# A flag branch placed ahead of the last store on the queue engine, and the flag read ahead of the last gated sum on VectorE

## The chip, the cores and the metric

The kernel runs on 8 cores of one Trainium2 chip, as one program that each core executes on its own eighth of the rows. The cores don't exchange data. A core has five engines with instruction streams of their own: TensorE (PE), VectorE (DVE), ScalarE (ACT), GpSimd (POOL) and SyncE (SP), which here only issues DMAs. They order their work by semaphores. The metric is the device time of the slowest core in microseconds.

## The reference

One graph attention layer over 8192 nodes with 128 features, with a residual and a layer norm. `adj` is a dense 8192 x 8192 matrix of 0 and 1.

```python
h = x @ W
e = leaky_relu((h @ a[:128])[:, None] + (h @ a[128:])[None, :], 0.2)
valid = (adj > 0) & (h.sum(axis=1) != 0)[None, :]
att = where(valid, softmax(where(valid, e, -1e9), axis=1), 0)
L, top = valid.sum(axis=1), att.max(axis=1)
attention = where(att >= 1e-4, att, 0) * L[:, None]
attention = where((top > 1e-4)[:, None], attention, 0)
out = layernorm(x + elu(h + attention @ h))
```

## The kernel before

Each core owns 1024 rows, cut into three chunks of 384, 384 and 256 rows (`WIDTHS`). For a chunk the kernel walks the 8192 neighbours in 64 tiles of 128. It doesn't take an exponential for each edge: the weight of an edge factors into a part of the row and a part of the neighbour, and which branch of the leaky ReLU holds is decided by a maximum. DVE makes the weights, PE and ACT the row statistics, DVE and POOL drop what lies under the threshold, and PE multiplies 64 tiles into one accumulator for a chunk (line 1256). All this is written out as five instruction streams, one for each engine, and nothing schedules them: what stands in a stream runs in that order.

That factoring holds while the neighbours' scores don't spread too far. So DVE computes one integer, `flag`, early in the run (lines 795 and 798), and four engines (SP, ACT, DVE, PE) branch on it at the very end of their streams: each waits for the semaphore `span_link`, loads the flag from on-chip memory into a register of its sequencer (`TENSOR_LOAD`, line 310), and compares and branches (`COMPARE_BRANCH`, line 310). Where the flag is 0, as with these inputs, the branch is taken to the block that ends the program, past the code of a second, plain way of computing everything. That code stays unused but lies in the stream: some 207 instructions on SP and far more on DVE and PE.

The end of a run looks like this. PE finishes the third chunk, ACT copies it out (`out_copy`, line 646), PE turns it over (`turn_out`, line 1264), DVE applies the gate (`gated(2)`, line 890), then the negatives, ELU, moments and the normalising (lines 899 to 943), with two short steps of ACT between them. The last of these raises `out_ready` to 8. SP waits for it, issues the third store (line 440), waits until all three stores have landed (`out_stored`), then reads the flag and branches. After that all engines meet in the block's closing barrier: each of SP, ACT, DVE and PE executes a `DRAIN` (line 97) that adds one to a semaphore, POOL waits for four of these, and releases all of them (`EVENT_SEMAPHORE`, line 97). This is the end of the span.

The first two stores are issued when chunks 0 and 1 are normalised, which DVE does in the middle of chunk 2 (`REST_AT`).

Of the kernel before, what the change touches and what calls it, by code (L numbers as in the profile page):

```python
# [13 lines left out]
def factored_attention(nc, flag, xT, x_own, adjT, W, a, out):  # L14
# [20 lines left out]
    NC = len(WIDTHS)  # L35
    R = sum(WIDTHS)
    NR = R // P
# [59 lines left out]
    with ctx:  # L97
# [3 lines left out]
        def sem(name):  # L101
            return nc.alloc_semaphore(name)
# [94 lines left out]
        span_link = sem("span_link")  # L197
# [53 lines left out]
        scale_ready = sem("scale_ready")  # L251
        out_ready = sem("out_ready")
        out_stored = sem("out_stored")


        x_again = sem("x_again")
# [47 lines left out]
        def plain_weights(c, j):  # L304
            return q_sb[:, j * WIDTHS[c]:(j + 1) * WIDTHS[c]]

        def if_too_spread(eng):

            eng.wait_ge(span_link, 2)
            return eng.If(eng.value_load(flag[0:1, 0:1]) > 0)  # L310

        def unit_of(c, j):
            return UNIT0[c] + j // UT[c]
# [96 lines left out]
        def rows(tensor, c):  # L410
            return tensor[:, TILE0[c]:TILE0[c] + NRC[c]]
# [16 lines left out]
        @block.sync  # L428
        def _(sp):
            sp.dma_start(W_sb[:, :], W).then_inc(weights_loaded, 16)  # L430
            sp.dma_start(a3[:, 0:1], a[0:F, :]).then_inc(weights_loaded, 16)
            sp.dma_start(a3[:, 1:2], a[F:2 * F, :]).then_inc(weights_loaded, 16)
            for s in range(NX):
                sp.dma_start(xT_sb[:, s * XC:(s + 1) * XC], xT[s]).then_inc(x_loaded[s], 16)  # L434

            sp.wait_ge(mm_done, (NC - 1) * NT)
            sp.dma_start(x_res, x_own).then_inc(x_res_loaded, 16)
            for c in range(NC):
                sp.wait_ge(out_ready, TILE0[c] + NRC[c])
                sp.dma_start(rows(out, c), rows(o_sb, c)).then_inc(out_stored, 16)  # L440
            sp.wait_ge(out_stored, 16 * NC)
            with if_too_spread(sp):
                for s in range(NX):
                    sp.dma_start(xT_sb[:, s * XC:(s + 1) * XC], xT[s]).then_inc(x_again, 16)

                sp.wait_ge(h_again, NH)
                for m, (c, i) in enumerate(again):
                    if m >= 2:

                        sp.wait_ge(adj_seen, (m - 1) * PT)  # L450
                    at = i * PT % UT[c] * WIDTHS[c]
                    sp.dma_start(plain_adj(m, c), adjT[c][i * PT // UT[c]][:, at:at + PT * WIDTHS[c]])\
                      .then_inc(adj_again[m % 2], 16)
                    if m + 1 == len(again) or again[m + 1][0] != c:

                        sp.wait_ge(mm_done, (NC + c + 1) * NT)
                        sp.dma_start(x_res, x_own).then_inc(x_res_loaded, 16)
                        sp.wait_ge(out_ready, NR + TILE0[c] + NRC[c])
                        sp.dma_start(rows(out, c), rows(o_sb, c)).then_inc(out_stored, 16)
                        sp.wait_ge(out_stored, 16 * (NC + c + 1))  # L460

        @block.gpsimd
        def _(pool):
# [259 lines left out]
        def _(dve):  # L723
# [215 lines left out]
            def normalised(c, turn=0):  # L939
                newton(c, turn)  # L940
                dve.wait_ge(scale_ready, turn * NC + c + 1)
                for r in range(TILE0[c], TILE0[c] + NRC[c]):
                    nc.vector.tensor_scalar(o_sb[:, r, :], h_own[:, r, :], mean_var[:, r, 0:1],
                                            root[:, 5, r:r + 1], ALU.subtract, ALU.mult)\
                      .then_inc(out_ready, 1)
# [10 lines left out]
            for c in range(NC):  # L956
                for j in range(NT):
                    for g in range(ahead, weights_until(c, j - 1)):
                        masks_ahead(g // NT, g % NT)
                        weights(g // NT, g % NT)  # L960
                        if g == NT + SUMS_AFTER - 1:
                            row_sums(0)
                        if g == NT + ODD_AFTER[0] - 1:
                            odd_tau(0)
                    ahead = weights_until(c, j - 1)
                    if not is_pools(c, j):
                        kept(c, j)
                    if c + 1 < NC and j == sums_at[c]:
                        row_sums(c + 1)
                    if c + 1 < NC and j == ODD_AFTER[c + 1]:  # L970
                        odd_tau(c + 1)
                    if j == 1:
                        row_gate(c)
                    for done in range(NC - 1):
                        if (c, j) == GATED_AT[done]:
                            gated(done)
                        if c == NC - 1:
                            if j == REST_AT["negatives"][done]:
                                negatives(done)
                            if j == REST_AT["elu"][done]:  # L980
                                elu(done)
                            if j == REST_AT["moments"][done]:
                                moments(done)
                            if j == REST_AT["normalised"][done]:
                                normalised(done)
            gated(2)
            negatives(2)
            elu(2)
# [3 lines left out]
            def plain_start():  # L992

                nc.vector.tensor_scalar(d_low[:, :], valid[:, :], -1.0, BIG, ALU.add, ALU.mult)\
                  .then_inc(lowered, 1)
                dve.wait_ge(lowered, 1)
                nc.vector.tensor_tensor(d_low[:, :], d_low[:, :], d_col, ALU.add).then_inc(lowered, 1)
                dve.wait_ge(out_stored, 16 * NC)
                for g in range(NH):
                    dve.wait_ge(h_again, g + 1)  # L1000
                    group = h_ps[g % NHB][:, :].rearrange("p (t f) -> p t f", f=F)
                    if (g + 1) * HB <= NR:
                        nc.vector.tensor_copy(h_own[:, g * HB:(g + 1) * HB, :], group)
                    nc.vector.tensor_copy(hD[:, g * HB:(g + 1) * HB, :], group).then_inc(h_kept, 1)
                dve.wait_ge(s_again, 2)
                for half in range(2):
                    nc.vector.tensor_copy(rho_row[:, half * 512:(half + 1) * 512], s_ps[half][:, :])\
                      .then_inc(s_kept, 1)
                dve.wait_ge(s_kept, 2)
                dve.wait_ge(lowered, 2)  # L1010
# [73 lines left out]
                dve.wait_ge(kept_link, n + 1)  # L1084
                nc.vector.tensor_tensor(place, place, tau_row[:, 0, 0:w], ALU.mult).then_inc(kept_ready, 1)

            with if_too_spread(dve):
                plain_start()
                for c in range(NC):
                    row_tops_again(c)  # L1090
                    dve.wait_ge(shift_spread, c + 1)

                    dve.wait_ge(out_stored, 16 * (NC + c))
                    for j in range(NT):
                        plain_tile(c, j)
                    plain_gate(c)
                    dve.wait_ge(least_kept_spread, c + 1)
                    dve.wait_ge(adj_seen, 2 * (c + 1) * NT)
                    for j in range(NT):
                        plain_kept(c, j)  # L1100
                    gated(c, 1)
                    negatives(c, 1)
                    elu(c, 1)
                    moments(c, 1)
                    normalised(c, 1)

        @block.tensor
        def _(pe):
# [191 lines left out]
                last.then_inc(done, 1)  # L1300

            def plain_start():
                pe.wait_ge(out_stored, 16 * NC)
                pe.wait_ge(x_again, 16 * NX)
                for g in range(NH):
                    if g >= NHB:
                        pe.wait_ge(h_kept, g + 1 - NHB)
                    for t in range(HB):
                        j = g * HB + t
                        last = nc.tensor.matmul(h_ps[g % NHB][:, t * F:(t + 1) * F],  # L1310
                                                xT_sb[:, j * P:(j + 1) * P], W_sb[:, :],
                                                start=True, stop=True)
                    last.then_inc(h_again, 1)
                for half in range(2):
                    for i in range(512 // P):
                        r = half * 512 // P + i
                        last = nc.tensor.transpose(s_ps[half][:, i * P:(i + 1) * P],
                                                   cols[:, r, 0:1].broadcast_to([P, P]), ident[:, :])
                    last.then_inc(s_again, 1)
                pe.wait_ge(h_kept, NH)  # L1320
                pe.wait_ge(s_kept, 2)
# [81 lines left out]
```

## Time and profile before

| | |
|---|---|
| median of 3 runs | 235.47 us (235.1 to 236.1) |
| the profiled execution's own time | 234.52 us |
| its span, first to last instruction, slowest core (core 0) | 232.6 us |
| spans of the eight cores | 227.8 to 232.6 us |
| TensorE busy | 198.1 us (85%) |
| VectorE busy | 186.5 us (80%) |
| ScalarE busy | 154.5 us (66%) |
| GpSimd busy | 140.3 us (60%) |

The profile is one execution, with the page made from the slowest core. Busy time counts only work of the engines themselves: waits, branches, loads of a register and the issue of DMAs belong to an engine's sequencer and are shown with a q behind its name (SPq, DVEq). The time of the execution is 1.9 us more than its span, 234.52 less 232.6: what lies before the first and after the last instruction of the program. A time that is quoted for one execution is read against 234.52 us, not against the median.

### The profile page before, as it was taken

Reading aid. Unit: us, or ns where it says so; the run is one execution under the profiler, and the core shown is the slowest. Engines: PE = TensorE matmul, PEld = TensorE weight load, DVE = VectorE, ACT = ScalarE, POOL = GpSimd, SP = SyncE. Lnnn points to the kernel's source line nnn. Section 1 sums busy time; section 2 is a strip of 40 time slices with the busy share of each in tenths; the row PEclk is TensorE's granted clock in tenths of the full one; section 3 lists DMA queues with packets and bytes.
Section 4 is the critical chain, followed back from the end, with each engine's and each line's share of the span. In section 5 each row is a group of like instructions: output and inputs, shape, how many; then the busy total and the mean of one; then the engine's idle time right before and its main releaser. Section 6 shows DMA issues by size and latency. Waiting matters only on the chain.

```text
span 232.6 us, 4612 instructions; the slowest of 8 cores (227.8 to 232.6 us)
## 1 busy us (share of the span) xinstructions
PE 198.1 (85%) x1623; PEld 129.7 (56%) x1623; DVE 186.5 (80%) x423; ACT 154.5 (66%) x318; POOL 140.3 (60%) x198
## 2 busy tenths in 40 slices
PE   7687519989996679999999998999999999999900
PEld 6013419856633545655656664655566668888800
DVE  2003969999994869998999989999999579999560
ACT  2021959885557779899999968979999627800020
POOL 1025844999893439879998854859878457900000
PEclk9799956979997557999999999999999999999965
DMA  3999999968759963765573445554700002000100
GB/s 64 313 308 149 161 159 150 142 115 138 128 81 166 160 112 43 135 125 97 100 135 48 85 82 96 90 93 63 117 4 1 0 4 90 0 0 4 67 8 28
DMA packets 6799, 22.47 MB, mean 97 GB/s; under 512 B 1008, under 2 KB 1520, under 8 KB 6768
## 3 DMA queue, kind: packets, MB, share of 16 engines
q0 software_dynamic: 4608, 16.78, 44.4%
q1 hardware_dynamic: 2160, 5.31, 7.3%
q8 instruction: 15, 0.25, 0.4%
q14 instruction: 16, 0.13, 0.2%
HBM read 38.34 MB, written 0.52 MB: 167 GB/s over the span
## 4 chain that ended last, share of the span: by engine, by line
PE 63%; DMA 10%; POOL 8%; DVE 6%; issue 4%; ACT 4%; SPq 2%; DVEq 0%; ACTq 0%
PE acc_ps L1256 46%; DMA mask<-in_adjT 6%; DMA q_sb<-in_xT 5%; PE stat_ps L1201 4%; PE stat_ps L1209 4%; PE acc_ps L1135 4%; ACT branch L631 3%; PE tau_ps L1216 2%; POOL mask L470 2%; DVE q_sb L839 2%; POOL hD L508 2%; POOL q_sb L530 2%; DVE q_sb L850 1%; POOL q_sb L526 1%; SPq L434 1%
## 5 line engine op out<-in xcount | busy, mean ns | idle before, releaser
L1256 PE MATMUL acc_ps<-q_sb,hD 128*128 128x384 f32 (+1 forms) x384 | 123.3, 468 | 2.8 <-DVE q_sb L850 2.1
L631 ACT ACTIVATE branch<-q_sb,b_steep 128x384 bf16<-128x384 f32 (+1 forms) x178 | 94.5, 567 | 20.0 <-DVE q_sb L839 9.9
L839 DVE SCALAR_TENSOR_TENSOR q_sb<-rho_ps,b_col,mask 128x384 f32<-128x384 f32 (+1 forms) x186 | 95.8, 560 | 1.8 <-PE acc_ps L1256 1.3
L517 POOL TENSOR_TENSOR q_sb<-q_sb,above 128x384 f32<-128x384 f32 (+1 forms) x90 | 79.9, 902 | 25.8 <-ACT above L670 24.4
L1256 PEld LDWEIGHTS acc_ps<-q_sb,hD 128*128 128x128 f32 x384 | 70.2, 192 | 36.4 <-POOL q_sb L517 7.8
L670 ACT ACTIVATE above<-tau_row,E_steep 128x384 bf16<-128x384 f32 (+1 forms) x90 | 51.8, 584 | 1.3 <-POOL q_sb L517 0.4
L1201 PEld LDWEIGHTS stat_ps<-mask_parts,mask 128*128 128x128 bf16 x512 | 29.2, 98 | 34.5 <-issue 18.5
L1201 PE MATMUL stat_ps<-mask_parts,mask 128*128 128x7 bf16 (+1 forms) x512 | 32.2, 168 | 14.2 <-DVE branch_parts L789 7.6
L850 DVE SCALAR_TENSOR_TENSOR q_sb<-tau_ps,E_even,q_sb 128x256 f32<-128x256 f32 (+1 forms) x72 | 34.2, 517 | 3.7 <-ACT tau_row L639 3.7
L470 POOL DMA_DIRECT2D mask<-in_adjT x32 | 22.5, 713 | 23.0 <-DMA q_sb<-in_xT 14.8
L1209 PE MATMUL stat_ps<-branch_parts,branch 128*128 128x6 bf16 x470 | 29.1, 166 | 0.0
L1209 PEld LDWEIGHTS stat_ps<-branch_parts,branch 128*128 128x128 bf16 x470 | 23.7, 97 | 0.0
L727 DVE TENSOR_SCALAR mask<-mask 128x3072 bf16<-128x3072 bf16 (+2 forms) x18 | 17.3, 961 | 3.6 <-DMA mask<-in_adjT 3.6
L850 DVE SCALAR_TENSOR_TENSOR q_sb<-rho_ps,E_even,q_sb 128x384 f32<-128x384 f32 x30 | 17.7, 607 | 0.0
L508 POOL TENSOR_TENSOR hD<-hD,D_sb 128x512 f32<-128x512 f32 x14 | 15.1, 1091 | 0.1
L1135 PE MATMUL acc_ps<-W_sb,q_sb 128*128 128x128 f32 x88 | 14.7, 322 | 0.0
L807 DVE TENSOR_SCALAR mask<-mask 128x3072 bf16<-128x3072 bf16 x7 | 11.8, 1680 | 2.2 <-DMA mask<-in_adjT 2.2
L1135 PEld LDWEIGHTS acc_ps<-W_sb,q_sb 128*128 128x128 f32 x88 | 12.7, 224 | 1.3 <-issue 1.3
L740 DVE COPY cols<-stat_ps 128x12 f32<-128x12 f32 x8 | 0.8, 163 | 14.7 <-PE stat_ps L1150 14.7
L1216 PE MATMUL tau_ps<-q_sb,D_sb 128*1 128x384 f32 x28 | 11.9, 508 | 0.0
L1162 PE MATMUL acc_ps<-q_sb,Wa 128*3 128x512 f32 x24 | 7.3, 732 | 3.1 <-DMA q_sb<-in_xT 3.1
L646 ACT COPY oT<-acc_ps 128x384 f32<-128x384 f32 (+1 forms) x3 | 1.3, 437 | 11.1 <-PE acc_ps L1256 11.1
(125 smaller groups left out, 112.3 us busy)
## 6 DMA issues: line engine op xcount, KB each, us to landing
mask<-in_adjT POOLq DMA_DIRECT2D x16, 384.0 KB, 7.2
mask<-in_adjT POOLq DMA_DIRECT2D x8, 768.0 KB, 8.2
q_sb<-in_xT SPq DMA_DIRECT2D x8, 512.0 KB, 9.7
mask<-in_adjT POOLq DMA_DIRECT2D x8, 512.0 KB, 6.0
q_sb<-in_x_own SPq DMA_DIRECT2D x1, 512.0 KB, 3.4
out_dram<-q_sb SPq DMA_DIRECT2D x2, 192.0 KB, 2.3
out_dram<-q_sb SPq DMA_DIRECT2D x1, 128.0 KB, 2.5
W_sb<-in_W SPq DMA_DIRECT2D x1, 64.0 KB, 2.0
```

The lines of the kernel that those rows point to most:

```text
L470: pool.dma_start(mask_unit(n), adjT[c][n - UNIT0[c]]).then_inc(adj_loaded[slot(n)], 16)
L508: nc.gpsimd.tensor_tensor(hD[:, tiles, :], source[:, tiles, :], D_sb[:, tiles, :].broadcast_to([P, HB, F]), ALU.mult)\
L517: nc.gpsimd.tensor_tensor(place, place, above[:, m % NB, 0:WIDTHS[c]], ALU.mult)\
L631: nc.scalar.activation(branch[:, n % NV, 0:WIDTHS[c]], weights_of(c, j)[0], ACT.Sigmoid, bias=b_steep[:, j:j + 1], scale=STEEP).then_inc(b ...
L670: nc.scalar.activation(above[:, m % NB, 0:WIDTHS[c]], tau_row[:, c % 2, 0:WIDTHS[c]], ACT.Sigmoid, bias=E_steep[:, j:j + 1], scale=-STEEPER)\
L727: nc.vector.tensor_scalar(mask_unit(n), mask_unit(n), 0.0, None, ALU.is_gt)\
L839: nc.vector.scalar_tensor_tensor(out=place, in0=rho_ps[c % 2][:, 0:WIDTHS[c]], scalar=b_col[:, j:j + 1], in1=mask_of(c, j), op0=ALU.max, o ...
L850: nc.vector.scalar_tensor_tensor(out=place, in0=tau_ps[c % 2][:, 0:WIDTHS[c]], scalar=E_even[:, j:j + 1], in1=place, op0=ALU.is_le, op1=AL ...
L1135: last = nc.tensor.matmul(h_ps[g % NHB][:, t * F:(t + 1) * F], xT_sb[:, j * P:(j + 1) * P], W_sb[:, :], start=True, stop=True)
L1201: last = nc.tensor.matmul(stat[:, SK * i:SK * i + (1 if direct else 7)], m[:, i * P:(i + 1) * P], mask_parts[:, j, 0:1 if direct else 7], ...
L1209: last = nc.tensor.matmul(stat[:, SK * i + 1:SK * i + 7], branch[:, at, i * P:(i + 1) * P], branch_parts[:, j, :], start=False, stop=(j == ...
L1256: nc.tensor.matmul(acc_ps[c % 2][:, 0:WIDTHS[c]], hD[:, j, :], weights_of(c, j)[0], start=(j == 0), stop=(j == NT - 1)).then_inc(mm_done, 1)
```

## The change

On SP, the branch on the flag now stands behind the second store and ahead of the third. The third store is common to both paths: its wait for `out_ready`, its issue, and the waits for the stores stand behind the conditional block. It has a semaphore of its own, `last_stored`. On DVE, the flag is loaded ahead of `gated(2)`, and only the comparison and the branch are left behind `normalised(2)`. The rest of the diff renumbers the waits of the unused plain path.

```diff
--- before.py
+++ after.py
@@ -251,6 +251,7 @@
         scale_ready = sem("scale_ready")
         out_ready = sem("out_ready")
         out_stored = sem("out_stored")
+        last_stored = sem("last_stored")
 
 
         x_again = sem("x_again")
@@ -304,10 +305,14 @@
         def plain_weights(c, j):
             return q_sb[:, j * WIDTHS[c]:(j + 1) * WIDTHS[c]]
 
+        def too_wide(eng):
+
+            eng.wait_ge(span_link, 2)
+            return eng.value_load(flag[0:1, 0:1])
+
         def if_too_spread(eng):
 
-            eng.wait_ge(span_link, 2)
-            return eng.If(eng.value_load(flag[0:1, 0:1]) > 0)
+            return eng.If(too_wide(eng) > 0)
 
         def unit_of(c, j):
             return UNIT0[c] + j // UT[c]
@@ -435,11 +440,13 @@
 
             sp.wait_ge(mm_done, (NC - 1) * NT)
             sp.dma_start(x_res, x_own).then_inc(x_res_loaded, 16)
-            for c in range(NC):
+            for c in range(NC - 1):
                 sp.wait_ge(out_ready, TILE0[c] + NRC[c])
                 sp.dma_start(rows(out, c), rows(o_sb, c)).then_inc(out_stored, 16)
-            sp.wait_ge(out_stored, 16 * NC)
+
             with if_too_spread(sp):
+                sp.wait_ge(out_ready, NR)
+                sp.wait_ge(out_stored, 16 * (NC - 1))
                 for s in range(NX):
                     sp.dma_start(xT_sb[:, s * XC:(s + 1) * XC], xT[s]).then_inc(x_again, 16)
 
@@ -456,8 +463,14 @@
                         sp.wait_ge(mm_done, (NC + c + 1) * NT)
                         sp.dma_start(x_res, x_own).then_inc(x_res_loaded, 16)
                         sp.wait_ge(out_ready, NR + TILE0[c] + NRC[c])
-                        sp.dma_start(rows(out, c), rows(o_sb, c)).then_inc(out_stored, 16)
-                        sp.wait_ge(out_stored, 16 * (NC + c + 1))
+                        if c + 1 < NC:
+                            sp.dma_start(rows(out, c), rows(o_sb, c)).then_inc(out_stored, 16)
+                            sp.wait_ge(out_stored, 16 * (NC + c))
+
+            sp.wait_ge(out_ready, NR)
+            sp.dma_start(rows(out, NC - 1), rows(o_sb, NC - 1)).then_inc(last_stored, 16)
+            sp.wait_ge(out_stored, 16 * (NC - 1))
+            sp.wait_ge(last_stored, 16)
 
         @block.gpsimd
         def _(pool):
@@ -983,6 +996,7 @@
                                 moments(done)
                             if j == REST_AT["normalised"][done]:
                                 normalised(done)
+            too_spread_for_dve = too_wide(dve)
             gated(2)
             negatives(2)
             elu(2)
@@ -995,7 +1009,7 @@
                   .then_inc(lowered, 1)
                 dve.wait_ge(lowered, 1)
                 nc.vector.tensor_tensor(d_low[:, :], d_low[:, :], d_col, ALU.add).then_inc(lowered, 1)
-                dve.wait_ge(out_stored, 16 * NC)
+                dve.wait_ge(out_stored, 16 * (NC - 1))
                 for g in range(NH):
                     dve.wait_ge(h_again, g + 1)
                     group = h_ps[g % NHB][:, :].rearrange("p (t f) -> p t f", f=F)
@@ -1084,13 +1098,13 @@
                 dve.wait_ge(kept_link, n + 1)
                 nc.vector.tensor_tensor(place, place, tau_row[:, 0, 0:w], ALU.mult).then_inc(kept_ready, 1)
 
-            with if_too_spread(dve):
+            with dve.If(too_spread_for_dve > 0):
                 plain_start()
                 for c in range(NC):
                     row_tops_again(c)
                     dve.wait_ge(shift_spread, c + 1)
 
-                    dve.wait_ge(out_stored, 16 * (NC + c))
+                    dve.wait_ge(out_stored, 16 * (NC - 1 + c))
                     for j in range(NT):
                         plain_tile(c, j)
                     plain_gate(c)
@@ -1300,7 +1314,7 @@
                 last.then_inc(done, 1)
 
             def plain_start():
-                pe.wait_ge(out_stored, 16 * NC)
+                pe.wait_ge(out_ready, NR)
                 pe.wait_ge(x_again, 16 * NX)
                 for g in range(NH):
                     if g >= NHB:
```

SP's stream behind the first two stores, before. `L310` is the load of the flag and the branch, and what follows up to the last row is the unused path:

```order
L440 DMA out_dram<-q_sb 128x384 [waits out_ready] x2
L440 DMA out_dram<-q_sb 128x256 [waits out_ready]
L310 TENSOR_LOAD flag [waits span_link,out_stored]
L310 COMPARE_AND_BRANCH
L444 DMA q_sb<-in_xT 128x1024 x8
L452 DMA q_sb<-in_adjT 128x768 [waits h_again]
```

The same place now, and the end of SP's stream, with the 207 instructions of the unused path between them cut out but for the first and the last ones:

```order
L445 DMA out_dram<-q_sb 128x384 [waits out_ready] x2
L311 TENSOR_LOAD flag [waits span_link]
L315 COMPARE_AND_BRANCH
L451 DMA q_sb<-in_xT 128x1024 [waits out_stored,out_ready]
L451 DMA q_sb<-in_xT 128x1024 x7
...
L447 UNCONDITIONAL_BRANCH [waits out_ready]
L471 DMA out_dram<-q_sb 128x256 [waits out_ready]
L97 UNCONDITIONAL_BRANCH [waits last_stored,out_stored]
```

The load and the branch have moved ahead of the 256-wide store. The last row is new on the path that is taken: an unconditional jump to the closing block, which carries the wait for the stores. Before, the taken branch itself led to the closing block. In SP's stream nothing else stands between this jump and its target.

DVE's stream from the last `kept` tiles (line 850) to the first instruction of the unused path, before:

```order
L850 SCALAR_TENSOR_TENSOR q_sb<-tau_ps,E_even,q_sb 128x256 [waits q_done] x3
L890 SCALAR_TENSOR_TENSOR h_own<-o_ps,gate,h_own 128x128 [waits o_turned,gate_ready]
...
L943 TENSOR_SCALAR q_sb<-h_own,mean_var,root 128x128
L310 TENSOR_LOAD flag [waits span_link]
L310 COMPARE_AND_BRANCH
L994 TENSOR_SCALAR d_low<-valid 128x64
```

and now:

```order
L863 SCALAR_TENSOR_TENSOR q_sb<-tau_ps,E_even,q_sb 128x256 [waits q_done] x3
L311 TENSOR_LOAD flag [waits span_link]
L903 SCALAR_TENSOR_TENSOR h_own<-o_ps,gate,h_own 128x128 [waits o_turned,gate_ready]
...
L956 TENSOR_SCALAR q_sb<-h_own,mean_var,root 128x128
L1101 COMPARE_AND_BRANCH
L1008 TENSOR_SCALAR d_low<-valid 128x64
```

Only the load has moved, from behind the last normalising instruction to ahead of the first gated one.

## Rows read from the trace of the kernel before

**Rows 1.** Spans and granted clock of the cores.

```profile
core 0: 232.6 us, clock 0.907
core 3: 227.8 us, clock 0.933
core 4: 232.0 us, clock 0.914
core 7: 232.2 us, clock 0.905
```

**Rows 2.** Timeline, 216 to 233 us: start, length, engine, line; idle before in brackets.

```profile
217.22 1.26 DVE L850 SCALAR_TENSOR_TENSOR q_sb<-tau_ps,E_even,q_sb 128x256 f32<-128x256 f32 x3
217.34 0.34 SPq L440 DMA_DIRECT2D out_dram<-q_sb  x1
...
221.88 0.61 DVE L890 SCALAR_TENSOR_TENSOR h_own<-o_ps,gate,h_own 128x128 f32<-128x128 f32 x2 [3.40 <-PE o_ps L1264]
...
226.11 0.60 DVE L943 TENSOR_SCALAR q_sb<-h_own,mean_var,root 128x128 f32<-128x128 f32 x2
226.74 0.33 SPq L440 DMA_DIRECT2D out_dram<-q_sb  x1
```

**Rows 3.** Line 310: count, duration ns min/median/max, first and last start us.

```profile
L310 PEldq COMPARE_BRANCH  x1: 3376/3376/3376, 221.9 to 221.9; - x1
L310 ACTq COMPARE_BRANCH  x1: 45/45/45, 225.8 to 225.8; - x1
L310 DVEq TENSOR_LOAD <-flag x1: 536/536/536, 226.1 to 226.1; - x1
L310 DVEq COMPARE_BRANCH  x1: 72/72/72, 226.7 to 226.7; - x1
L310 SPq TENSOR_LOAD <-flag x1: 456/456/456, 229.3 to 229.3; - x1
L310 SPq COMPARE_BRANCH  x1: 45/45/45, 229.8 to 229.8; - x1
```

**Rows 4.** Line 97, the closing barrier, in the same columns.

```profile
L97 PEldq DRAIN  x1: 73/73/73, 225.3 to 225.3; - x1
L97 ACTq DRAIN  x1: 81/81/81, 228.5 to 228.5; - x1
L97 DVEq DRAIN  x1: 61/61/61, 229.6 to 229.6; - x1
L97 SPq DRAIN  x1: 48/48/48, 232.4 to 232.4; - x1
L97 PEldq EVENT_SEMAPHORE  x1: 51/51/51, 232.6 to 232.6; - x1
```

**Rows 5.** DMA packets in the window 229.8 to 232.4 us.

```profile
q14 instruction: 2, 0.02, 2.4%
```

**Rows 6.** Windows: length, busy of the engines, clock, DMA share, GB/s.

```profile
230.60:231.30 0.70, 0.00 (x0) 0.00 (x0) 0.00 (x0) 0.00 (x0) 0.00 (x0) 0.50 0.04 12
231.30:232.40 1.10, 0.00 (x0) 0.00 (x0) 0.00 (x0) 0.00 (x0) 0.00 (x0) 0.50 0.00 0
```

**Rows 7.** SP's wait instruction of line 309.

```profile
L309 SPq EVENT_SEMAPHORE  x1: 17/17/17, 227.1 to 227.1; - x1
```

**Rows 8.** DMA queues of the page: packets, MB, share.

```profile
q8 instruction: 15, 0.25, 0.4%
q14 instruction: 16, 0.13, 0.2%
```

**Rows 9.** Core 7, lines 310 and 97.

```profile
L310 SPq TENSOR_LOAD <-flag x1: 460/460/460, 228.9 to 228.9; - x1
...
L97 DVEq DRAIN  x1: 26/26/26, 229.1 to 229.1; - x1
L97 SPq DRAIN  x1: 13/13/13, 232.0 to 232.0; - x1
```

**Rows 10.** Core 2, line 310, PE.

```profile
L310 PEldq COMPARE_BRANCH  x1: 3956/3956/3956, 219.5 to 219.5; - x1
```

## The prediction

> **What bounds the kernel now.** I read the spans of the cores first, then the timeline of the last 16 us of the slowest core, then the two lines on which the sequencers branch and meet, because the change touches nothing before 217 us. The slowest core is core 0 with 232.6 us, and cores 4 and 7 are within 0.6 us of it [rows 1]. Any gain must therefore come on all cores alike.
>
> The timeline's last rows show DVE normalising from 226.11 us for 0.60 us, and SP issuing the third store at 226.74 us [rows 2]. No engine works after that, yet the span runs on to 232.6 us: about 5.9 us in which only sequencers and DMAs do something. The rows of line 310 and line 97 fill it in. SP loads the flag at 229.3 us [rows 3]. This load waits for the landing of the stores, so 229.3 is also when the third store has landed, 2.5 us after its issue. The load takes 456 ns, the branch starts at 229.8 us and is done in 45 ns, but SP's next instruction, its `DRAIN`, starts only at 232.4 us [rows 4]. The barrier closes 0.2 us later. In the 2.6 us from the branch to the drain two packets of the instruction queue run, 0.02 MB, so about 8 KB each [rows 5]. The windows show DMA at 12 GB/s from 230.6 to 231.3 us and nothing from 231.3 us to the drain [rows 6]. So the sequencer first waits for a page of code, and then takes over 1 us more before it executes the first instruction of it.
>
> The other three engines show the same price: ACT's branch starts at 225.8 and its drain at 228.5 us (2.7 us), DVE's at 226.7 and 229.6 us (2.9 us), and PE's branch itself is booked with 3376 ns [rows 3, 4]. What decides the end is the one that begins last, SP's. Its chain is: store issued 226.74, landed 229.3, load 0.5, jump 2.6, drain, barrier. On core 7 the same chain reads 228.9 to 232.0 us [rows 9].
>
> **SP: load and far jump leave the path.** From the start of the load to the start of the drain are 232.4 less 229.3, that is 3.1 us on core 0 and 3.1 us on core 7 [rows 3, 4, 9]. All of it now runs behind the second store. That store is issued at 217.34 us for 0.34 us [rows 2]. Behind it come the load (0.46 us), the branch (0.05) and the fetch (2.6), so SP stands ready at its wait for `out_ready` at about 217.7 + 3.1 = 220.8 us. The third store may go at 226.74 us. The cover is 5.9 us, more than twice the fetch. SP has no other work there, and no other queue's transfers run through it, so I cost the moved pair at nothing. Without the cover it would cost its 3.1 us again.
>
> **SP: what is added behind the landing.** Two instructions: a wait for `last_stored`, like the one of line 309 with 17 ns [rows 7], some 0.05 us with the gap to the next, and the unconditional jump to the closing block. The trace has no such jump. It can't cost less than nothing. The cheapest row is the branch itself with 45 ns on SP, the dearest of SP's the far jump with 2.6 us [rows 3, 4]. The difference between them is a page of code that has to be brought. Here the target is the very next instruction, so it should be on the page that SP holds or on the one behind it, which after 220.8 us had 5.9 us to arrive. I take 0.25 us, near the 45 ns but with something for restarting, since rows 6 show that a sequencer does not resume at once when it has the code. Both ends stay for the range: 0.05 and 2.6 us.
>
> How code is fetched bears on this. The packets of queue 14, 16 with 0.13 MB, are 8 KB each, and those of queue 8, 15 with 0.25 MB, are 16 KB each [rows 8]. The Trainium skill, "Runtime: NRT & Kernel Launch", section "Instruction fetch mechanics", says that an engine holds two blocks of 16 KiB, 256 instructions each, and that only a taken branch to outside them has to fetch. By this rule the new jump costs nothing to speak of, and my sum stands; but by the rule's own block size SP's far jump, over some 207 instructions, would often have stayed inside too, and it did not. Either the blocks of SP are the 8 KB of the packets, and the rule holds, or every taken jump fetches, and it falls: that is the first rival below. The skill's "Advanced Engine Details and Errata", section "Control Flow Timing", gives about 51 ns for an unconditional branch; by that figure the sum would gain 3.0 us instead of 2.8, an estimate that I do not use.
>
> **DVE: the load moves.** Before, DVE's load starts at 226.1 us, beside the normalising, takes 536 ns and pushes the branch to 226.7 us; the drain follows at 229.6 us [rows 3, 4]. Now the load stands ahead of the first gated sum, where DVE is idle for 3.40 us until 221.88 us [rows 2]. It needs 0.54 us of that, and `span_link` was raised long before. So it costs nothing, and if it first waited for the `kept` tiles to be finished (218.5 us) it would still be over at 219.1 us. DVE's branch can start at 226.1 or, if it has to wait for the normalising, at 226.7 us. Its drain then comes at 229.0 to 229.6 us. ACT's at 228.5 and PE's at 225.3 us don't move [rows 4].
>
> **The sum.** The third store lands at 229.3. Wait 0.05, jump 0.25: SP's drain at 229.6 us, at or behind DVE's. From SP's drain to the end there are 0.2 us (232.4 to 232.6). The span becomes 229.8 us, a gain of 3.1 - 0.05 - 0.25 = 2.8 us. With the load left on DVE the drain there (229.6) would be level with SP's, so the DVE edit is worth 0 to 0.1 us and matters only as an assurance. What lies outside the span, 234.52 less 232.6 or 1.9 us, I leave as it is. The profiled execution would be 234.52 - 2.8 = 231.7 us. It was 0.95 us below the median of the runs; the gain is a fixed piece at the end and doesn't scale, so the median becomes 235.47 - 2.8 = 232.7 us.
>
> **Rivals.** First, every taken jump fetches, near or far. For it speaks that four engines with code of very different length behind the branch all stall 2.6 to 3.4 us [rows 3, 4]; against it, that all four targets are far. Then SP's drain comes at 229.3 + 0.05 + 2.6 = 231.95, the end at 232.2, and the gain is 0.4 us: 235.1 us, within what can be told from no change.
>
> Second, the code behind the end is late. After a jump each sequencer brings a second page; the two packets of rows 5 are one for SP's jump and one that follows DVE's. Before, DVE's page came well ahead of the end of the span; now the span ends at 229.8 us, before it. If an engine needs it for what runs in the 1.9 us outside the span, up to about 1 us comes back there: gain 1.8, 233.7 us. Against it speaks that SP itself was in that position before, just past its jump when the span ended.
>
> Third, the slower side. The new jump carries the wait for the stores and is priced as PE's branch, which is booked with 3.4 us on core 0 and 4.0 us on core 2 [rows 3, 10]. Then SP's drain comes at 229.3 + 0.05 + 4.0 = 233.35 instead of 232.4: 0.95 us later, 236.4 us. It decides from a jump above 3.05 us on. SP's own far jump took 2.6 us, and a near one should not be dearer, so I give it little. The other way in which the change could do nothing, a fetch behind the second store that is not over when the third may go, would need 8.5 us for it.
>
> **How the numbers follow.** Forecast 0.77, first rival 0.11, second 0.08, third 0.04. About 0.5%, 1.2 us, is what a measurement of this kernel can tell from no change. The forecast and the second rival are faster by more than that, 0.85; the first rival gives the same, and I add nothing to it from the others: 0.11. The third, with 0.9 us, would mostly fall on "slower" once the scatter of the runs is added: 0.04. The likeliest case alone has 232.4 (jump at 0.05 us, 3.0 us gained) to 233.1 us; with the scatter of the medians, of which the runs before show 235.1 to 236.1, I take 231.9. Upwards the range takes in the second rival and jumps of up to about 1.5 us, 234.3. The first and third rival stay outside, 0.15.
>
> **What would show it.** In the profile after, SP's load and branch must stand near 217.7 and 218.2 us, the third store at about 0.03 us behind the end of the normalising as before, and SP's drain some 0.3 us behind the landing. DVE's load should lie near 218 us, its branch at 226.1 to 226.7 us and its drain before SP's. A second pair of fetched pages on SP behind the landing and a drain at 232 us would prove the first rival. A span of 229.8 us with an execution over 232.5 us would speak for the second. The forecast is wrong if the drain of another engine than SP closes the barrier by more than 0.3 us, or if the time from SP's last wait to its drain is above 1 us.

## The result and the profile after

The changed kernel takes 233.45 us on the median of its runs. Against the kernel before in the same comparison the ratio is 0.9882, with a 95% interval of 0.9846 to 0.9918: 2.8 us less on 235.5 us (1.9 to 3.6 us). In a second comparison, on another occasion, it was 0.9887 (0.9846 to 0.9927). Runs whose time was disturbed on one half of the chip (one of 244 us among them) are left out of the ratio but not out of the median, which would be 232.97 us without that one. The forecast was 232.7 us, within 231.9 to 234.3 us, and a gain of 2.8 us.

The profiled execution took 233.93 us with a span of 232.1 us on its slowest core. That is only 0.5 us under the span before, and it would mislead to read the gain from it. The slowest core is now core 1, and its last store was issued at 228.97 us, 2.2 us later than on core 0 before: the work ahead of the store varies by some microseconds from core to core and run to run. The change acts behind that issue, so I read all tails from it on. These are rows of the changed kernel's timeline, line 471 being the last store (start, length, engine, line):

```profile
220.08 1.26 DVE L863 SCALAR_TENSOR_TENSOR q_sb<-tau_ps,E_even,q_sb 128x256 f32<-128x256 f32 x3
220.19 0.34 SPq L445 DMA_DIRECT2D out_dram<-q_sb  x1
...
228.34 0.60 DVE L956 TENSOR_SCALAR q_sb<-h_own,mean_var,root 128x128 f32<-128x128 f32 x2
228.97 0.33 SPq L471 DMA_DIRECT2D out_dram<-q_sb  x1
```

The sequencers' rows of the same core by line (count, duration in ns, first and last start):

```profile
L311 DVEq TENSOR_LOAD <-flag x1: 543/543/543, 219.3 to 219.3; - x1
L311 SPq TENSOR_LOAD <-flag x1: 459/459/459, 220.6 to 220.6; - x1
...
L315 SPq COMPARE_BRANCH  x1: 50/50/50, 221.1 to 221.1; - x1
L315 ACTq COMPARE_BRANCH  x1: 45/45/45, 228.0 to 228.0; - x1
...
L1101 DVEq COMPARE_BRANCH  x1: 72/72/72, 228.4 to 228.4; - x1
...
L473 SPq EVENT_SEMAPHORE  x1: 17/17/17, 231.6 to 231.6; - x1
...
L97 ACTq DRAIN  x1: 45/45/45, 231.6 to 231.6; - x1
L97 SPq COMPARE_BRANCH  x1: 38/38/38, 231.7 to 231.7; - x1
L97 SPq DRAIN  x1: 7/7/7, 231.8 to 231.8; - x1
L97 DVEq DRAIN  x1: 27/27/27, 231.9 to 231.9; - x1
...
L97 PEldq EVENT_SEMAPHORE  x1: 51/51/51, 232.1 to 232.1; - x1
```

SP's load and far jump stand right behind the second store. Behind the last store's landing at 231.6 us there is the wait, the new jump, which the profile shows as a `COMPARE_BRANCH` of line 97 with 38 ns, and the drain at 231.8 us. Where [rows 3] and [rows 4] had 3.1 us from landing to drain, there are 0.2 us. But DVE's drain, not SP's, is the last one here: its branch starts at 228.4 us and the drain follows 3.5 us later, against 2.9 us before. ACT's jump has grown as well, from 2.7 to 3.6 us (228.0 to 231.6).

For all kernels below I took from the traces, for each of the eight cores, times counted from the start of the last store's issue, and the means are compared. A kernel has one profile unless a second is named, so a mean stands for eight cores of one execution. Landing is the start of SP's first instruction that waited for the store.

| mean of 8 cores, us behind the issue | landing | ACT drain | DVE drain | end (least to most) |
|---|---|---|---|---|
| before | 2.65 | 1.73 | 2.96 | 6.07 (5.84 to 6.57) |
| changed | 2.56 | 2.25 | 2.76 | 3.11 (2.92 to 3.21) |
| changed, second profile | 2.45 | 2.09 | 2.67 | 3.01 (2.81 to 3.27) |

The end comes 2.97 us earlier behind the issue, and even the latest core now (3.21 us) is 2.6 us ahead of the earliest one before (5.84 us). The way from PE's last product of the third chunk to the issue of the last store is unchanged, 5.87 us before and 5.86 us now on the mean.

### The profile page after: what moved, and what is told of

It reads as the page before. It is cut to its first block, busy times and chain, and to the rows that moved or that the text cites. A ratio compares the mean times of both kernels' runs of the same rounds, so it can differ in the third digit from the quotient of the medians.

```text
span 232.1 us, 4613 instructions; the slowest of 8 cores (226.0 to 232.1 us)
## 1 busy us (share of the span) xinstructions
PE 200.0 (86%) x1623; PEld 130.3 (56%) x1623; DVE 186.8 (80%) x423; ACT 154.7 (67%) x318; POOL 140.4 (60%) x198
## 4 chain that ended last, share of the span: by engine, by line
PE 62%; DMA 16%; DVE 7%; POOL 5%; issue 4%; ACT 2%; SPq 2%; DVEq 0%; ACTq 0%
PE acc_ps L1270 47%; DMA mask<-in_adjT 10%; DMA q_sb<-in_xT 5%; PE stat_ps L1215 4%; PE acc_ps L1149 4%; PE stat_ps L1223 4%; DVE q_sb L852 3%; PE tau_ps L1230 2%; POOL mask L483 2%; DVE q_sb L863 1%; SPq L439 1%; ACT branch L644 1%; POOL q_sb L530 1%; POOL hD L521 1%; PE o_ps L1149 1%
## 5 line engine op out<-in xcount | busy, mean ns | idle before, releaser
L820 DVE TENSOR_SCALAR mask<-mask 128x3072 bf16<-128x3072 bf16 x7 | 11.1, 1581 | 3.6 <-DMA mask<-in_adjT 3.6
L1176 PE MATMUL acc_ps<-q_sb,Wa 128*3 128x512 f32 x24 | 8.7, 888 | 2.5 <-DMA q_sb<-in_xT 2.4
L604 ACT COPY q_sb<-acc_ps 99x512 f32<-99x512 f32 x3 | 1.8, 587 | 10.9 <-PE acc_ps L1176 10.9
```

## The experiments

### Each half of the change alone

SP's part alone: DVE loads its flag behind the last steps again.

```diff
-            too_spread_for_dve = too_wide(dve)
             gated(2)
 ...
-            with dve.If(too_spread_for_dve > 0):
+            with if_too_spread(dve):
```

> SP's part of the change alone; DVE loads its flag behind the last normalising again. In the changed kernel's profile DVE's drain came 2.8 to 2.96 us behind the issue of the last store on six of eight cores, the same as before the change, although its branch started 0.57 us earlier; it stood about 0.3 us behind the landing both times. Theory A: the code fetch of DVE's jump is held until the last store has landed, so where the branch starts doesn't matter. Then here DVE's drain is again 2.8 to 3.0 us behind the store's issue, the end 3.1 us behind it (3.11 on the mean of the cores in the changed kernel), the time is within 0.1 us of the changed kernel, and ACT's jump is back at 2.7 us. Theory B: DVE's jump now costs a fixed 3.4 us from the branch, and moving the load won 0.5 us. Then DVE's drain is at 3.4 and the end at 3.6 us behind the issue. Both: 2.4 to 2.9 us faster than before.

Measured: ratio 0.9853 (0.9803 to 0.9904). Landing 2.73, ACT's drain 1.67, DVE's 3.04, end 3.31 us on the means. SP's move carries the gain. DVE's drain is at 3.0 and not at 3.4 us although its branch started 0.57 us later than in the changed kernel, which looked like theory A. The end, at 3.3 us, fits neither theory's 3.1 or 3.6 us.

DVE's part alone, on the kernel before:

> DVE's part alone, SP as before. DVE's drain is nowhere near the end here (before: 2.9 us behind the issue of the last store, SP's drain 5.6 us). All theories: the time is that of before within 0.3%, the end 6.07 us behind the store's issue. Theory A (crowding of the fetches) adds: DVE's branch starts at -0.62 us, its drain stays at 2.8 to 3.0 us, and ACT's drain goes from 1.6 to 1.85 us to about 2.4 us. Theory B (the longer jumps came with SP's part): DVE's drain comes at 2.3 us and ACT's stays at 1.75 us.

Measured: ratio 0.9984 (0.9944 to 1.0025), no change in time that can be told. The theory A of this run (the fetches crowd each other) is another than that of the run before (the fetch waits for the landing). ACT's drain moved to 2.03 us, in the direction that the crowding gives but by half of what was expected; DVE's came at 2.61 us, under the 2.8 of theory A and over the 2.3 of theory B. What neither theory expected: the store landed at 2.30 us instead of 2.65, and the end was at 5.74 instead of 6.07 us. DVE's page of code (the 8 KB that its jump has to fetch) starts at 0.40 us behind the store's issue on most cores here, before at 0.97 us, while the store's own data run from 0.8 us on. So the moment at which DVE fetches its page seems to touch the store.

The comparison was repeated with the changed kernel and SP's part alone in one group:

> The changed kernel itself, unaltered, beside the kernels of this group on one chip, since landings of the last store differ from chip to chip. Theory A: its DVE drain stands 0.25 to 0.37 us behind the landing of the last store on most cores. New question: in the run with DVE's part alone the last store landed 2.3 us behind its issue on the mean of the cores, in the other three kernels of that group 2.6 to 2.75 us. If DVE's page of code, fetched in the middle of the store's data (packet at 0.96 us behind the issue), is what delays the store, then here, with the packet at 0.43 us, the landing is 0.3 us shorter than in the kernel with SP's part alone. If that was chance, both land alike.

> SP's part alone once more, for the comparison with the changed kernel on one chip. If DVE's load, by its place, decides when DVE's page is fetched and so delays the store: landing 0.3 us later than in the changed kernel, end at 3.3 us behind the store's issue against 3.0. If not: the same end within 0.1 us.

Measured: landing 2.45 us in the changed kernel, 2.64 us with SP's part alone; end 3.01 against 3.20 us. So the DVE edit is worth 0.2 us in the tail here; between the kernel before and DVE's part alone it was 0.3 us. The time of the run can't resolve this: 232.4 us for the one and a single 232.03 us for the other.

### What makes a jump dear

The kernel before, with the unused path on SP cut short. The branch stays behind the landing.

```diff
                 for s in range(NX):
                     sp.dma_start(xT_sb[:, s * XC:(s + 1) * XC], xT[s]).then_inc(x_again, 16)
-
-                sp.wait_ge(h_again, NH)
-                for m, (c, i) in enumerate(again):
-...
```

> The kernel before, with SP's unused path cut from 207 to 9 instructions (its loads of the second way are left out, which these inputs never run). SP's branch still stands behind the landing, but its target is near. If a jump is dear because its target is on a page that the sequencer doesn't hold, SP's 2.6 us from branch to drain shrink to about 0.2 us, the end goes from 6.07 to about 3.6 us behind the store's issue, and the kernel is 2.4 us faster than before without anything moved. If every taken conditional branch on a loaded flag fetches, near or far, nothing changes: 6.07 us.

> As the short skip, but with 101 instructions (6.5 KB of code) left between SP's branch and its target. The code packets of SP's queue are 8 KB. If SP holds its page and the next one, the target is held and the jump costs 0.2 us here too; if it holds only the one on which it stands, the target is on the next page in most positions and the jump costs 2.6 us.

The second one keeps `enumerate(again[:90])`. Measured, the slowest core of the short one and then of the medium one:

```profile
L310 SPq TENSOR_LOAD <-flag x1: 458/458/458, 229.3 to 229.3; - x1
L310 SPq COMPARE_BRANCH  x1: 45/45/45, 229.8 to 229.8; - x1
...
L97 SPq DRAIN  x1: 7/7/7, 230.0 to 230.0; - x1
```

```profile
L310 SPq TENSOR_LOAD <-flag x1: 458/458/458, 229.9 to 229.9; - x1
L310 SPq COMPARE_BRANCH  x1: 45/45/45, 230.4 to 230.4; - x1
...
L97 SPq DRAIN  x1: 25/25/25, 230.9 to 230.9; - x1
```

From branch to drain it is 0.2 us over 9 instructions, 0.5 us over 101, and 2.6 us over 207 [rows 3, 4]. Nothing was moved; the same branch at the same place became cheap because its target came near. The end is at 3.65 and 3.85 us on the means, against 6.07, and the short one's ratio is 0.9892 (0.9838 to 0.9946). So the 2.6 us are the fetch of a page of code that isn't there, not the price of a taken branch. The medium one had no stall of a fetch on any of the eight cores either (0.46 us). Its target was nevertheless on another page than the branch. In the kernel before, SP fetches one more page when its jump has arrived: a packet of 8 KB starts 0.55 to 0.84 us behind its drain. The medium kernel has this packet too, 0.56 to 0.95 us behind SP's drain on every core. The short one doesn't: the packets there are those of ACT and DVE, some 0.6 us behind their own drains. So in the medium kernel SP moved to a page that it already held; the short jump stayed on its own. All cores run the same code, so this is one position of the branch on its page and not eight. Why a held target on another page costs 0.3 us more than a near one was not looked into.

This decides what the prediction left open about the rule of the Trainium skill ("Runtime: NRT & Kernel Launch", "Instruction fetch mechanics"): a taken branch whose target is outside the two blocks that the engine holds stalls for a fetch. The runs agree with that: 2.6 us where the page was not held, 0.2 and 0.5 us where it was. They don't agree with the 16 KiB, 256 instructions, that the section gives for a block. By that figure a jump over 207 instructions ends in the block of the branch or in the next one, and it stalled all the same. With 8 KB for a block of SP, the size of the code packets [rows 8], all three jumps fit: at the section's 64 bytes to an instruction a block is some 128 instructions, an estimate, more than 101 and fewer than 207.

### Is DVE's jump held by the store's landing?

In the changed kernel DVE's drain stood about 0.3 us behind the landing on six of eight cores, and in the kernel before on all eight. To see whether one releases the other, the last store was made larger:

```diff
-            for c in range(NC - 1):
+            for c in range(NC - 2):
 ...
-            sp.dma_start(rows(out, NC - 1), rows(o_sb, NC - 1)).then_inc(last_stored, 16)
-            sp.wait_ge(out_stored, 16 * (NC - 1))
+            sp.dma_start(out[:, TILE0[NC - 2]:NR], o_sb[:, TILE0[NC - 2]:NR]).then_inc(last_stored, 16)
+            sp.wait_ge(out_stored, 16 * (NC - 2))
```

> The changed kernel with chunk 1's rows stored together with the last chunk's: 320 KB in the last store instead of 128 KB (the plain path is not kept in step with this, it never runs here). The store lands later, by some 0.6 to 1.2 us. Theory A, DVE's jump is held until the store has landed: DVE's drain moves with it, to 0.3 us behind the new landing, and its jump from 3.4 to over 4 us. Theory B, DVE's jump takes a time of its own: its drain stays at 2.8 to 2.9 us behind the store's issue and well before the landing.

```profile
L97 ACTq DRAIN  x1: 53/53/53, 229.0 to 229.0; - x1
L97 DVEq DRAIN  x1: 27/27/27, 229.4 to 229.4; - x1
L97 SPq COMPARE_BRANCH  x1: 38/38/38, 229.6 to 229.6; - x1
L97 SPq DRAIN  x1: 7/7/7, 229.8 to 229.8; - x1
```

Theory A falls. The store landed at 2.88 us on the mean instead of 2.45, but DVE's drain stayed at 2.66 us, now ahead of the landing. They still move together from core to core: on seven of the eight DVE's drain is 0.09 to 0.18 us ahead of the landing, while the landing itself lies between 2.62 and 2.99 us. So the two are late together without one releasing the other, and what they share was not tested. (2.5 times the data cost only 0.4 us of landing, less than I had expected.)

### Which fetch crowds the store

DVE, ACT, or both branch ahead of their last steps, which then stand in both arms. For DVE:

```diff
+            def last_steps():
+                gated(2)
+                negatives(2)
+                elu(2)
+                moments(2)
+                normalised(2)
 ...
+            with if_too_spread(dve):
+                last_steps()
                 plain_start()
 ...
+            with dve.Else():
+                last_steps()
```

and in the same way for ACT with `out_copy(2)`, `exp_of_g(2)` and `inverse_root(2)`.

> On top of the changed kernel, DVE and ACT branch ahead of their steps for the last chunk, which stand in both arms of the branch, so neither fetches code behind the last store's issue, and nothing but PE's second page runs beside it. Theory A (fetches are held by the store, and one of them delays it): landing at 2.3 us or less, DVE's and ACT's drains before it, SP's closes the barrier; end 2.3 + 0.22 + 0.26 = 2.8 us behind the issue, 0.3 us before the changed kernel's. If the store is not delayed by fetches: landing 2.5, end 3.0, 0.1 us gained (DVE's lateness alone). Danger: DVE's jump (2.9 us) must fit in its idle time of 3.4 us; if it comes late, the last store is issued up to 0.5 us later.

> On top of the changed kernel only DVE branches ahead of its last steps; ACT jumps where it did, 0.95 us ahead of the store's issue. So far (means of the cores, behind the store's issue): with DVE's page fetched at 0.96 us the store lands at 2.64 to 2.76 us, with the page at 0.4 us at 2.30 to 2.56 us, with neither DVE's nor ACT's at 1.97 us. Theory C, each fetch that is under way beside the store adds to its landing, and each fetch to the next one: without DVE's, ACT's drain is at 1.7 us or earlier, the landing is at 2.0 to 2.1 us, the end at 2.5 us. Theory D, one fetch is enough to cost the full delay: landing stays at 2.4 us and above, end at 2.9 us.

> The mirror of the last one: only ACT branches ahead, DVE jumps at 0.62 us ahead of the store's issue as in the changed kernel. Theory C: DVE's fetch is no longer behind ACT's, so DVE's drain comes at 2.3 us instead of 2.7, the landing at 2.1 to 2.3 us, and the end at 2.6 to 2.8 us. Theory D: landing at 2.4 us and above, DVE's drain at 2.6 us and above, end at 2.9 us and above.

| mean of 8 cores, us behind the issue | landing | ACT drain | DVE drain | end (least to most) |
|---|---|---|---|---|
| changed, second profile: both fetch | 2.45 | 2.09 | 2.67 | 3.01 (2.81 to 3.27) |
| only ACT fetches (DVE ahead) | 2.02 | 1.61 | -0.62 | 2.46 (2.28 to 2.75) |
| only DVE fetches (ACT ahead) | 2.07 | -1.45 | 2.27 | 2.58 (2.43 to 2.76) |
| neither (both ahead) | 1.97 | -1.45 | -0.62 | 2.42 (2.28 to 2.65) |

The first and the last row are of one group of runs, the two between of another, and the store's landing differs somewhat between groups (2.56 and 2.45 us for the changed kernel). The differences read here are larger, 0.4 to 0.5 us. One fetch beside the store costs it little (0.05 and 0.1 us, no more than the groups differ), so D falls. C's numbers for the two kernels came out within 0.04 us, but not its reason: two fetches cost the store 0.5 us, more than the two alone together, so they don't simply add. Each of the two jumps is also 0.4 to 0.5 us longer when the other one runs: DVE's drain 2.67 against 2.27, ACT's 2.09 against 1.61. What the traces show is this crowding of two code fetches and a store that come within 1.5 us of each other. By what resource they meet was not tested.

There is a fourth party. PE's second page, 16 KB on another queue, starts between 0.8 us ahead of the store's issue and 0.6 us behind it in these kernels, and no experiment moved it. Where it starts late, the store tends to land late: in the changed kernel the latest landing, 2.71 us, is on core 7, whose page starts 0.53 us behind the issue, in the second profile the latest, 2.74 us, on core 3 with 0.56 us. It doesn't make the difference above. Without the two cores of the first and of the last row on which this page starts latest (-0.06 us or later), the landings are 2.37 us with both fetches and 1.92 us with neither; the two rows between have no such core.

DVE's branch ahead of the gated sum does fit in its idle time: the way from PE's last product to the store's issue is 5.86 us in all four kernels. With both ahead, SP alone closes the barrier; the slowest core of that profile:

```profile
L97 ACTq DRAIN  x1: 234/234/234, 226.1 to 226.1; - x1
L97 PEldq DRAIN  x1: 72/72/72, 226.2 to 226.2; - x1
L97 DVEq DRAIN  x1: 641/641/641, 226.9 to 226.9; - x1
L97 SPq COMPARE_BRANCH  x1: 38/38/38, 229.5 to 229.5; - x1
L97 SPq DRAIN  x1: 7/7/7, 229.6 to 229.6; - x1
```

Its ratio to the kernel before is 0.9841 (0.9821 to 0.9860), beside 0.9887 (0.9846 to 0.9927) for the changed kernel in the same group. In the tails it is 0.6 us better than the changed kernel, where 0.1 or 0.3 us had been expected. The intervals of the two ratios overlap, so the times alone don't settle it. The tails do, as far as one profile of each can: the latest end with both ahead, 2.65 us, is ahead of the earliest of the changed kernel, 2.81 us.

### A smaller last store

On top of both branches ahead, the last store in two pieces:

```diff
-            sp.wait_ge(out_ready, NR)
-            sp.dma_start(rows(out, NC - 1), rows(o_sb, NC - 1)).then_inc(last_stored, 16)
+            for r in range(TILE0[NC - 1], NR):
+                sp.wait_ge(out_ready, r + 1)
+                sp.dma_start(out[:, r:r + 1], o_sb[:, r:r + 1]).then_inc(last_stored, 16)
```

> On top of the kernel with DVE's and ACT's branches ahead, SP stores the last chunk in two pieces of 64 KB, each as soon as its 128 rows are normalised. SP issues the first some 0.3 us earlier, the second about 0.1 us later than the one store before, since an issue holds SP for 0.33 us. The store's data took 0.6 us there (0.8 to 1.4 us behind the issue); half of it takes 0.3 us. If the amount of data decides the landing: landing 1.97 - 0.3 = 1.7 us behind the second issue, the end 0.2 us earlier. If the fixed part decides: nothing gained or 0.1 us lost.

Measured: ratio 0.9827 (0.9783 to 0.9871), not to be told from one store. In the tails it is worse. The second piece is issued 0.12 us later behind PE's last product (5.98 against 5.86 us), and it lands 2.25 us behind its issue instead of 1.97, between 1.78 and 2.62 us on the cores: the end is 0.4 us later, more than either expectation had. Not all of it need be the second piece. The three cores that land at 2.58 to 2.62 us have PE's page at 0.40 us ahead of the second issue to 0.09 us behind it, and the four on which it starts 0.65 us or more ahead land at 1.78 to 2.19 us, 2.00 on the mean, as with one store. The two causes were not separated.

In a variant ACT's queue issued the first piece, so that SP issued the second at once:

> As the split store, but the first piece is issued by ACT's queue, so SP issues the second one the moment it is normalised. If amount decides: the end 0.3 us earlier than with both branches ahead and one store. If the first issue by ACT is slow or its landing is late (the trace so far shows no DMA issued by ACT), the end is set by it.

The two issues stand 0.25 us apart, and on core 1 both pieces are traced with their landings:

```profile
228.13 0.37 ACTq L741 DMA_DIRECT2D out_dram<-q_sb  x1
228.38 0.33 SPq L471 DMA_DIRECT2D out_dram<-q_sb  x1
```

```profile
q10 hardware_dynamic: 144, 0.07, 4.8%
q8 instruction: 1, 0.02, 1.1%
...
out_dram<-q_sb ACTq DMA_DIRECT2D x1, 64.0 KB, 1.7
out_dram<-q_sb SPq DMA_DIRECT2D x1, 64.0 KB, 2.8
```

(The first fence is of the slowest core, the second of core 1.) The mean landing is 2.01 us and the end 2.45 us, the same as with one store. Core 1 needs 2.85 us, where PE's second page of code is fetched in the middle of the stores. Five cores land at 1.73 to 1.85 us, a little under the 1.84 to 2.21 us of one store; so less data may help where nothing else runs, but the two pieces together gain nothing on the mean. The single run took 232.79 us. No version was found that beats one store with the branches ahead on SP, DVE and ACT.

## Why the prediction was right, and where a step was off

- **Load and far jump leave SP's path, 3.1 us, at no cost behind the second store.** Right. On core 1 the load starts at 220.6 us, 0.4 us behind the second store's issue; the last store's issue still follows the end of the normalising by 0.03 us.
- **What is added behind the landing, 0.05 and 0.25 us.** It was 0.22 us in all, from the start of the wait to the drain, on every core. Over-sized by 0.08 us, well inside the bounds of 0.05 and 2.6 us. The first rival, every taken jump fetches, is refuted by this row and by the short path.
- **SP's drain at or behind DVE's.** This step failed. It took DVE's jump over as it was, 2.9 us, from a branch at 226.1 us. The branch did start 0.57 us earlier, but the jump grew from 3.0 to 3.4 us on the mean, because it then runs closer to ACT's (2.9 us with ACT's out of the way), and DVE's drain closed the barrier on six of eight cores, by 0.05 to 0.14 us. On these six the end came 0.30 to 0.42 us behind SP's drain, against 0.22 us on the two where SP was last. ACT's drain, which the prediction had unmoved, went from 1.73 to 2.25 us, without a price here.
- **The DVE edit, 0 to 0.1 us.** Under-sized. It is worth about 0.2 us in the tail, and not for the reason that the prediction had: DVE's page is fetched 0.4 instead of 1.0 us behind the store's issue, out of the middle of the store's data, and the store lands earlier (2.45 against 2.64 us in one group). The load itself cost nothing: on core 1 it ran at 219.3 us, before the last kept tiles, which stand ahead of it in the stream, had started (220.08 us).
- **The sum.** 2.8 us forecast, 2.97 us in the tails, 2.8 us (1.9 to 3.6) in the times. The 0.2 us more in the tails are SP's: the load and the far jump had taken 3.18 us on the mean of the cores and not 3.1, and the added part was 0.08 us cheaper. Two things that the sum left out cancelled, and that was luck: the store landed 0.09 us earlier, and the end came 0.08 us later behind SP's drain, through DVE. The forecast of a span of 229.8 us was not met by the slowest core, with 232.1 us, since I took the work ahead of the store as that of one profile; the mean span of the cores fell from 230.7 to 229.0 us.
- **The second rival** had an execution that keeps part of the gain outside the span. That part was 1.9 us before and is 1.8 us now (233.93 less 232.1): nothing comes back.
- **The third rival**, a jump priced as PE's, is refuted by the 38 ns and the drain 0.16 us behind it.

## What to carry to other kernels

Look at what stands between the last landing and the last barrier: here 3.1 of 235 us were a flag's load and a jump that could run at any time after the flag was known. A branch over a long unused path cost 2.6 to 2.9 us on SP, and 2.7 to 3.7 us on the means of the other three engines; that this is a fetch of code was tried with a near target on SP alone. So put such a branch where the engine idles, or keep the skipped code short. And read such a gain from the last common event, the store's issue, on all cores: between the slowest cores of two profiles it showed as 0.5 us instead of 3.

## What was not expected of the hardware

A jump on SP took 0.2 us over 9 instructions, 0.5 us over 101, and 2.6 us over 207. Two fetches of code beside a store of 128 KB delayed it from 1.97 to 2.45 us, and each other by 0.4 to 0.5 us, while one fetch alone cost the store some 0.1 us, no more than two groups of runs differ. A store of 320 KB landed only 0.4 us later than one of 128 KB.
